# A pair-interaction tower on one core: the gathers' indices loaded alone and first, blocks within couples as plain steps, and one narrower pair chunk per half

**Profiler page.** How to read it: one execution, slowest core, us unless ns; L and a number is a source line. 1 busy time by engine, 2 the same in 40 slices (tenths; PEclk the granted TensorE clock), 3 DMA queues, 4 the chain that set the end, 5 groups by cost and what they waited for, 6 DMA issues and landing times.

```text
span 234.4 us, 4616 instructions
## 1 busy us (share of the span) xinstructions
PE 221.6 (95%) x1532; PEld 132.1 (56%) x1532; DVE 173.3 (74%) x160; ACT 122.1 (52%) x880; POOL 115.2 (49%) x126
## 2 busy tenths in 40 slices
PE   7798797999999999999999989999999999999996
PEld 7676555554554555554665446464544746564583
DVE  0902565589999789988898970989999999597020
ACT  2011001004969953997759433949893692785121
POOL 1777777777777777777777777760000000000000
PEclk9999999999999999999999999999999999999999
DMA  5715731433499825444337141333232200000000
GB/s 180 296 29 171 239 113 29 132 107 112 119 303 370 298 69 177 114 120 125 106 66 257 28 120 23 112 122 95 89 108 76 89 0 3 1 0 3 0 0 0
DMA packets 10857, 25.79 MB, mean 110 GB/s; under 512 B 3154, under 2 KB 3794, under 8 KB 10707
## 3 DMA queue, kind: packets, MB, share of 16 engines
q1 hardware_dynamic: 6706, 20.53, 25.4%
q0 software_dynamic: 3840, 3.94, 8.0%
q10 hardware_dynamic: 288, 1.05, 1.4%
HBM read 25.50 MB, written 0.00 MB: 109 GB/s over the span
## 4 chain that ended last, share of the span: by engine, by line
PE 76%; POOL 10%; issue 5%; DMA 4%; DVE 3%; ACT 3%; DVEq 0%
PE ps L683 27%; PE ps L698 15%; PE ps L669 15%; POOL emb L449 10%; PE ps L707 5%; PE ps L676 3%; PE ps L642 3%; PE ps L753 3%; PE ps L763 3%; DMA ids_and_rows<-in_ids 2%; DMA emb<-in_tbl,ids_and_rows 2%; ACT row_prod L482 1%; DVE prod L551 1%; PE ps L771 1%; DVE row_sums L556 1%
## 5 line engine op out<-in xcount | busy, mean ns | idle before, releaser
L449 POOL DMA_INDIRECT emb<-in_tbl,ids_and_rows x120 | 114.5, 954 | 41.0 <-issue 36.3
L551 DVE TENSOR_TENSOR prod<-ps,et 128x1024 f32<-128x1024 f32 x80 | 95.0, 1216 | 33.5 <-PE ps L683 33.3
L482 ACT ACTIVATE row_prod<-row_prod 128x64 f32<-128x64 f32 x416 | 99.4, 244 | 2.5 <-DVE row_prod L534 2.4
L683 PE MATMUL ps<-et,kw 64*128 64x256 f32 x640 | 83.6, 389 | 3.5 <-issue 2.1
L683 PEld LDWEIGHTS ps<-et,kw 64*128 64x128 f32 x640 | 60.2, 186 | 38.4 <-issue 35.3
L482 ACT ACTIVATION_READ_ACCUMULATOR row_prod<-row_prod 128x1 f32 x416 | 79.2, 190 | 0.0
L534 DVE TENSOR_TENSOR row_prod<-ps,emb 128x1024 f32<-128x1024 f32 x40 | 48.6, 1215 | 3.3 <-PE ps L669 3.2
L669 PE MATMUL ps<-kw,et 64*128 64x512 f32 x160 | 42.6, 608 | 0.2 <-DVE prod L551 0.2
L698 PE MATMUL ps<-prod,sel 128*32 128x512 f32 x336 | 41.0, 599 | 0.0
L467 ACT ACTIVATE et<-ps 128x256 f32<-128x256 f32 (+1 forms) x21 | 9.9, 470 | 46.2 <-PE ps L642 46.2
L698 PEld LDWEIGHTS ps<-prod,sel 128*32 128x32 f32 x336 | 8.9, 109 | 22.8 <-issue 14.5
(11 more groups left out here) (39 smaller groups left out, 87.1 us busy)
## 6 DMA issues: line engine op xcount, KB each, us to landing
kw<-in_k_chunks SPq DMA_DIRECT2D x32, 512.0 KB, 3.5
emb<-in_tbl,ids_and_rows POOLq DMA_INDIRECT x120, 2.5
w_sb<-in_w_t SPq DMA_DIRECT2D x1, 1536.0 KB
w_sb<-in_w SPq DMA_DIRECT2D x2, 512.0 KB
pij<-in_ids_t ACTq DMA_DIRECT2D x1, 512.0 KB, 5.0
emb<-in_lookup_tables ACTq DMA_DIRECT2D x1, 512.0 KB, 7.2
emb<-in_lookup_tables SPq DMA_DIRECT2D x1, 512.0 KB, 7.3
w1d_raw<-in_w_dense SPq DMA_DIRECT2D x1, 256.0 KB
```

The source lines that it names most:

```text
L449: pool.indirect_dma_start(emb[:, bt, (2 * c + x) * D:(2 * c + x + 1) * D], None, tables[f], bass.IndirectOffsetOnAxis(ids_sb[:, f, bt:bt + ...
L482: last = nc.scalar.activation(pairs, pairs, ACT.Copy, accum_out=row_sums[:, h * HBT + STEPS[h][i][4], row:row + 1])
L551: nc.vector.tensor_tensor(to, t, e, ALU.mult).then_inc(prod_ready, 1)
L683: last = nc.tensor.matmul(t[:, jj, x * HB:(x + 1) * HB], kw[own, (own_at + x) * P:(own_at + x + 1) * P], et[own, n, cols(h)], start=True, ...
```

**Starting point.**

| what | before |
|---|---|
| median of 3 runs | 236.57 us (234.9 to 236.77) |
| the profiled execution: time, span of the trace | 236.42 us, 234.4 us |
| busy in the span: TensorE, VectorE, ScalarE, GpSimd | 95%, 74%, 52%, 49% |
| granted TensorE clock in the span | 1.00 |
| TensorE busy from 12 to 48 us | 30.7 of 36 us |
| TensorE busy from 48 to 110 us | 62.0 of 62 us |
| TensorE busy from 110 to 160 us | 47.9 of 50 us |
| TensorE busy from 160 to 215 us | 55.0 of 55 us |
| matmuls on the identity between the first couples (`KEEP_BUSY`) | 6.0 us |
| one-hot matmuls of the two looked-up couples | 8.68 to 15.8 us |
| median from issue to landing: one gather; a 512 KB chunk of weights; a table loaded whole | 2.5 us; 3.5 us; 7.2 us |
| VectorE, one multiply of a step | 1.22 us |

**Task.**

```python
e = jnp.stack([tbl_f[ids[:, f]] for f in range(32)], axis=1)   # 512 x 32 x 64
rows, cols = np.triu_indices(32, k=1)
p, q = e[:, rows, :], e[:, cols, :]
pij = jnp.einsum('bpe,dpe,bpd->bp', p, kernel, q)              # 512 x 496
z = pij @ W.T + b                                              # 256 wide
h = jnp.concatenate([z, dense_ctx], axis=1)
h = jnp.maximum(h @ W_top1 + b_top1, 0.0)                      # 512 wide
h = jnp.maximum(h @ W_top2 + b_top2, 0.0)                      # 256 wide
y = h @ W_top3
```

**Patch.**

- Loads: the gathers' indices (64 KB) are now a load of their own and the first of SyncE's queue; the indices of the lookup with the row numbers (640 KB, spread over the partitions ahead of time) come second in the same queue, in place of a broadcast load on ScalarE's queue. ScalarE waits for the gathers' indices before it issues its table.
- A "diags" step (the pairs within couples) now covers one quad of couples, not two, with the four 64x128 blocks of an ordinary step, half of each zero; there are 8 such steps in place of 4. VectorE multiplies all 128 partitions at once, not 64 twice.
- 21 blocks of fields are worked by rows in place of 20: 42 "rows" steps and 78 pair and singles steps, where there were 40 and 80; 64 steps in a half, where there were 62. Rows steps start earlier in the half, and VectorE reduces 17 of them in place of 14.
- The last fill of a half (12 or 10 steps) is packed: each 512-column sum is done as two 256-column sums, into neighbouring rows of the same strip, so the fill makes one chunk of `pij` and not two. A half has five chunks in place of six, and the last one, after the early part of `z`, is one in place of two.
- Fewer matmuls on the identity: 9 in place of 14 at the start, 12 in place of 22 between the first couples; chunks of weights are fetched 6 steps ahead in place of 16, couples 3 in place of 2; the first half's MLP has other places.

```diff
+LOOKUP_COLS = (2 * LOOKED_UP + 1) * HB
...
-CHUNK_LEAD = 16
+CHUNK_LEAD = 6
...
-ROW_BLOCKS = (((8, 1), (9, 1), (10, 1), (11, 1), (12, 1), (12, 2), (14, 2), (15, 1), (15, 2)),
-              ((6, 0), (7, 0), (8, 1), (9, 0), (9, 1), (10, 0), (12, 0), (12, 1), (13, 2), (14, 1), (14, 2)))
-
-ROW_FROM = (15, 4)
+ROW_BLOCKS = (((8, 1), (9, 1), (10, 1), (11, 1), (12, 2), (13, 1), (14, 1), (14, 2), (15, 1), (15, 2)),
+              ((4, 0), (7, 0), (8, 0), (9, 0), (10, 0), (10, 1), (11, 0), (12, 1), (13, 2), (14, 0), (15, 0)))
+
+ROW_FROM = (6, 0)
+ROW_RATE = (1.25, 1.35)
 ROW_SLOTS = 6
 ROW_PARTS = 4
 PART_STEPS = 1.0
 
-DVE_ROWS_AT = ((0, 3, 11, 15), (0, 2, 3, 7, 10, 12, 13, 14, 20, 21))
-
-WARM_UPS = 14
-
-KEEP_BUSY = {2: 6, 3: 6, 4: 4, 6: 6}
+DVE_ROWS_AT = ((0, 3, 5, 8, 13, 15, 18), (0, 1, 4, 6, 7, 11, 13, 17, 19, 20))
+
+WARM_UPS = 9
+
+KEEP_BUSY = {3: 5, 4: 3, 5: 4}
...
-MLP_AT = (1, 9, 28, 39, 42)
+MLP_AT = (12, 15, 26, 34, 36)
 NEAR = 8
-COUPLE_LEAD = 2
+COUPLE_LEAD = 3
...
-        steps.append(("singles", 4 * a + 3, 4 * a, at, 0))
-        if a % 2:
-            steps.append(("diags", 4 * a + 3, 4 * a - 4, at + 2, 0))
+        steps += [("singles", 4 * a + 3, 4 * a, at, 0), ("diags", 4 * a + 3, 4 * a, at + 2, 0)]
         at += 4
     merged, taken = [], 0
     for x, step in enumerate(steps):
         merged.append(step)
-        if x >= ROW_FROM[h] and taken < len(by_rows) and by_rows[taken][1] <= step[1]:
+        while taken < min(len(by_rows), (x - ROW_FROM[h]) * ROW_RATE[h]) and by_rows[taken][1] <= step[1]:
...
-def chunks_of(h):
-
-    rows = [(SUM_CHUNKS + c, min(P, ROWS[h] - c * P)) for c in range(-(-ROWS[h] // P))]
-    early = 2 * FILLS[h] - 2
-    return [(c, P) for c in range(early)] + rows + [(c, P) for c in range(early, early + 2)]
+def packed(h, f):
+
+    return len(SUMMED[h]) - f * FILL_STEPS <= FILL_STEPS // 2
+
+
+def sum_chunks(h, f):
+    return [(2 * f, P)] if packed(h, f) else [(2 * f, P), (2 * f + 1, P)]
+
+
+def row_chunks(h):
+
+    return [(SUM_CHUNKS + c, min(P, ROWS[h] - c * P)) for c in range(-(-ROWS[h] // P))]
+
+
+def early_chunks(h):
+
+    return [c for f in range(FILLS[h] - 1) for c in sum_chunks(h, f)] + row_chunks(h)
...
-    if kind == "diags":
-        return [(m + 2 * x, m + 2 * x + 1) for x in range(4)]
...
         for x, (m, n) in enumerate(groups_of(step)):
             at = (step[3] + x) * P
             for jj in range(2):
                 rows = slice(jj * D, (jj + 1) * D)
                 own = FIELD_ORDER[2 * n + jj]
-                for half, f in enumerate(fields_of(m)):
-                    out[rows, at + half * D:at + (half + 1) * D] = kernel_block(k, f, own)
+                if step[0] == "diags":
+                    own, other = fields_of((m, n)[jj])[::1 - 2 * jj]
+                    out[rows, at + (1 - jj) * D:at + (2 - jj) * D] = kernel_block(k, other, own)
+                else:
+                    for half, f in enumerate(fields_of(m)):
+                        out[rows, at + half * D:at + (half + 1) * D] = kernel_block(k, f, own)
...
-            sp.dma_start(ids_and_rows[:, :], ids).then_inc(ids_loaded, 16)
+            sp.dma_start(ids_sb[:, :, :], ids).then_inc(ids_loaded, 16)
+            sp.dma_start(lookup_sb, lookup_in).then_inc(lookup_in_loaded, 16)
...
-            act.dma_start(ids_all.rearrange("p f b -> p (f b)"), ids_t.broadcast_to([P, 2 * LOOKED_UP * HB])
-                          ).then_inc(lookup_ids_loaded, 16)
+
+            act.wait_ge(ids_loaded, 16)
             act.dma_start(tbl[:, 1], lookup_tables[1]).then_inc(tables_loaded[1], 16)
...
-            dve.wait_ge(lookup_ids_loaded, 16)
-            dve.wait_ge(ids_loaded, 16)
+            dve.wait_ge(lookup_in_loaded, 16)
...
-                to = prod[:, a % PROD_SLOTS, :, :].rearrange("p j (g b) -> p j g b", b=HB)
-                t = t.rearrange("p j (g b) -> p j g b", b=HB)
                 if kind == "diags":
-
-                    for half in range(2):
-                        own = slice(half * D, (half + 1) * D)
-                        e = et[own, m + half:m + 8:2, cols(h)].rearrange("p (g j) b -> p j g b", j=2)
-                        last = nc.vector.tensor_tensor(to[own], t[own], e, ALU.mult)
-                    last.then_inc(prod_ready, 1)
-                    return
-                pick = slice(m, m + 2) if kind == "pair" else slice(m, m + 3, 2)
-                e = et[:, pick, cols(h)].unsqueeze(1).broadcast_to([P, 2, 2, HB])
-                nc.vector.tensor_tensor(to, t, e, ALU.mult).then_inc(prod_ready, 1)
+                    e = et[:, m:m + 4, cols(h)].rearrange("p (g j) b -> p j g b", j=2)
+                else:
+                    pick = slice(m, m + 2) if kind == "pair" else slice(m, m + 3, 2)
+                    e = et[:, pick, cols(h)].unsqueeze(1).broadcast_to([P, 2, 2, HB])
+                nc.vector.tensor_tensor(prod[:, a % PROD_SLOTS, :, :].rearrange("p j (g b) -> p j g b", b=HB),
+                                        t.rearrange("p j (g b) -> p j g b", b=HB), e, ALU.mult).then_inc(prod_ready, 1)
...
-                elif kind == "diags":
-                    for x, couples in enumerate(groups_of(step)):
-                        for half, c in enumerate(couples):
-                            other = slice((1 - half) * D, (2 - half) * D)
-                            w_at = own_at * P + x // 2 * P + x % 2 * D
-                            last = nc.tensor.matmul(t[half * D:(half + 1) * D, x % 2, x // 2 * HB:(x // 2 + 1) * HB],
-                                                    kw[other, w_at:w_at + D], et[other, c, cols(h)],
-                                                    start=True, stop=True)
                 else:
                     for x, (m, n) in enumerate(groups_of(step)):
                         for jj in range(2):
                             own = slice(jj * D, (jj + 1) * D)
+                            right = (m, n)[jj] if kind == "diags" else n
                             last = nc.tensor.matmul(t[:, jj, x * HB:(x + 1) * HB],
                                                     kw[own, (own_at + x) * P:(own_at + x + 1) * P],
-                                                    et[own, n, cols(h)], start=True, stop=True)
+                                                    et[own, right, cols(h)], start=True, stop=True)
...
-                    last = nc.tensor.matmul(ps[STRIP * (x % 4):STRIP * (x % 4 + 1), ACC, :],
-                                            sel[:, STRIP - 2 - 2 * at:2 * STRIP - 2 - 2 * at],
-                                            prod[:, PRODUCTS.index((h, SUMMED[h][a])) % PROD_SLOTS, x % 2, :],
-                                            start=(at == 0), stop=(at == fill_steps // 2 - 1))
+                    of = prod[:, PRODUCTS.index((h, SUMMED[h][a])) % PROD_SLOTS, x % 2, :]
+                    groups = 2 if packed(h, f) else 1
+                    for g in range(groups):
+                        if groups == 2:
+                            place, moving, part = 2 * at + g, of[:, g * HB:(g + 1) * HB], slice(0, HB)
+                        else:
+                            place, moving, part = at, of, slice(0, 2 * HB)
+                        last = nc.tensor.matmul(ps[STRIP * (x % 4):STRIP * (x % 4 + 1), ACC, part],
+                                                sel[:, STRIP - 2 - 2 * place:2 * STRIP - 2 - 2 * place], moving,
+                                                start=(at == 0 and g == 0),
+                                                stop=(at == fill_steps // 2 - 1 and g == groups - 1))
...
-                    z_parts(h, chunks_of(h)[:-2], True, False)
+                    z_parts(h, early_chunks(h), True, False)
                 elif kind == "z_late":
                     pe.wait_ge(prod_ready, (h + 1) * N_STEPS)
                     pe.wait_ge(pij_ready, fill_taken(h, FILLS[h] - 1))
-                    z_parts(h, chunks_of(h)[-2:], False, True)
+                    z_parts(h, sum_chunks(h, FILLS[h] - 1), not early_chunks(h), True)
```

More of the change, by code:

```diff
@@ L264, in chunk_weights @@
     for step in STEPS[0]:
-        if step[0] == "diags":
-            for x, couples in enumerate(groups_of(step)):
-                for half, c in enumerate(couples):
[L270 to L273, removed]
         for x, (m, n) in enumerate(groups_of(step)):
@@ L288, in slot_pairs @@
         fill, at = divmod(a, FILL_STEPS)
-        for x, (m, n) in enumerate(groups_of(STEPS[h][i])[:2]):
+        for x, (m, n) in enumerate(groups_of(STEPS[h][i])):
             for jj in range(2):
-                row = (2 * fill + x) * P + STRIP * (2 * (a % 2) + jj) + 2 * (at // 2)
+                row = 2 * fill * P + STRIP * (2 * (a % 2) + jj)
+                row += 2 * (at // 2 * 2 + x) if packed(h, fill) else x * P + 2 * (at // 2)
                 if STEPS[h][i][0] == "diags":
-                    for half, c in enumerate(groups_of(STEPS[h][i])[2 * x + jj]):
-                        rows[row + half] = pair_index(*fields_of(c))
```

(29 more changed lines are left out.)

**Forecast.** Gathers were taken to bound the kernel up to 40 us, TensorE's work from 48 us. Gains of 2.7 us at the start, 0.4 us of TensorE work and 0.2 us of copy gave 233.3 us, between 229.5 and 240.5 us.

**Outcome.** The edit cost 0.72% of the run time.

| what | before | after |
|---|---|---|
| median of 20 runs each | 235.31 us | 237.44 us |
| ratio after to before | | 1.0072, 95% interval 1.0051 to 1.0094 |
| the profiled execution: time, span of the trace | 236.42 us, 234.4 us | 237.67 us, 235.5 us |
| granted TensorE clock over the span | 1.00 | 0.986 |
| TensorE busy | 221.6 us | 221.3 us |

What follows compares the result with a forecast made beforehand.

Steps and rivals of the forecast that it cites:

- gathers that start sooner: Kernel start: indices loaded first land in 2.5 us, so gathers start some 2.7 us sooner; counted as 2.7 us gained.
- 0.4 us less work for TensorE: TensorE's steps: -1.5 us from plain and diags steps, +2.1 rows, +1.0 sums, -2.0 pair chunks; sum -0.4 us.
- a copy shortened by 0.2 us: Last copy of sums: being shorter, it gives 0.2 us.
- stays about where it is: Lookup at the start: its tables landed at 8.4 us before; its timing was expected to stay about the same.
- the largest term of the forecast: Kernel start: the 2.7 us expected from loading the gathers' indices alone at the head of their queue.
- three more reductions: VectorE's row reductions: three more at 1.2 us each, counted as no loss because VectorE has slack.
- The narrow sums: Last fills: 44 wide sums become 88 narrow ones, taken at half the price each, as columns are the same.
- the rival of two sums in a row that can't overlap: Last fills: a narrow sum costs a wide one's 0.244 us, adding 10.7 us, ending at 244.0 us; no separate chance given.
- The gathers' indices: Kernel start: their small load, alone at its queue's head, should land about as a gather does, in 2.5 us.

**Why the prediction was wrong.**

The forecast was 233.3 us, 3.3 us below the kernel before: 2.7 us from gathers that start sooner, 0.4 us less work for TensorE, and a copy shortened by 0.2 us. Measured were 2.1 us more than before, at 237.44 us. (The forecast set out from 236.57 us, the median of three executions of the kernel before; beside the kernel after it took 235.31 us.) By stretches of the trace, the start was to give 2.7 us and the rest 0.6 us; the start lost 0.7 us and the rest 0.4 us.

**The main cause: the lookup ended 4.0 us later, at 19.85 us for 15.81, while the gathers began 3.2 us sooner.** The forecast said that the lookup (the one-hot matmuls that give the first two couples) "stays about where it is". It did not, and the later table and the five matmuls on the identity taken away at the start stood in the sum at nothing. ScalarE's table was now issued after the gathers' indices had landed (2.73 us, before: 1.16 us), behind 1.2 MB of SyncE's loads (64, 640 and 512 KB) and beside its first chunks, and took 7.7 us: it landed at 10.4 us and not at 8.4. With nine identity matmuls at the start in place of 14, TensorE was through with them at 5.7 us, had 0.65 us of lookup to do, and stood from 7.65 to 10.53 us. The granted clock fell to 0.50, that is to 1.2 GHz, within this stand and stayed there up to 15.8 us, and the rest of the lookup took 9.3 us where all of it had taken 7.1. The first pair step started at 21.32 us and not at 18.67, and by the time the first eight couples were worked the kernel was 0.7 us behind the one before, not ahead.

Two repairs show it, each alone. With the wait ahead of the table's issue taken away the first pair step came at 18.06 us, and the kernel took 0.9955 of the kernel before (0.9927 to 0.9982) in place of 1.0072 (1.0051 to 1.0094). With 24 identity matmuls in place of nine, and the table as late as ever, the clock stayed at full, the lookup took 6.7 us, the first pair step came at 18.70 us, and the kernel took 0.9951 (0.9926 to 0.9976). For the second repair the gain is 1.9 us by the spans and by the medians of the times, and 1.2%, 2.8 us, by the ratios: the kernel before took 235.31 us beside the kernel after and 236.53 us beside the repairs. The converse fits: the new loads put alone into the kernel before, with its 14 identity matmuls, changed its time by a factor of 1.0040 (0.9990 to 1.0091), though the loads held the largest term of the forecast. What an early table and 24 identity matmuls give together was not run.

That TensorE's clock has two levels, and that a TensorE left idle falls to the lower, is what the Trainium skill says in "TensorE: Matmul & The Clock Gate", Part 1, where it also describes matmuls that start at the low clock after each wait for a DMA. The trace agrees: 0.50 behind the stand, 1.00 ahead of it. The Trainium skill's "DMA: Bandwidth & Descriptors", Issuing engines are not separate DMA queues, says that loads of different engines interleave on the same 16 DMA engines. The runs agree: the same 512 KB table on the same queue took 4.0 us when it was issued first and 7.7 us when it was issued behind SyncE's loads.

**VectorE was taken to have slack.** The forecast gave it three more reductions and put them at nothing. It has slack over the span (75% busy), but not in the last 12 us of the first half, where two reductions behind each other now fall to it (from 108.4 us, 2.3 us), behind rows steps in fours; the kernel before had none there. From 108 to 120 us it was busy for 11.8 of 12 us and TensorE stood 2.4 us, not 1.1 as before, of it 1.4 us in two waits for VectorE; the stretch from the first eight couples to the half's end took 67.1 us and not 65.6, with the same work for TensorE (64.6 and 64.7 us busy). With 24 identity matmuls at the start and three of the reductions given to ScalarE the half ended 1.5 us sooner than with these matmuls alone, which shows the cause; the kernel as a whole then took 247.33 us, as VectorE waited 8.7 us for ScalarE and the clock fell to half twice.

**TensorE's work did not shrink.** The forecast summed it to 0.4 us less. Its busy time went from 221.6 to 221.3 us, near that sum, but by luck: the fewer identity matmuls took 4.0 us out of it, the slow lookup put 2.9 us in, and without both it rose by about 0.8 us. The sum took the busy time of each group for its price, though the groups overlap at their edges: those of the kernel before add up to 237.9 us, 16.3 us more than TensorE was busy. Which of the terms is off is not shown.

**What held.** The narrow sums: 0.124 us each, half of a wide one's 0.244, so the rival of two sums in a row that can't overlap, which would have ended at 244.0 us, did not come. The gathers' indices: landed at 2.7 us, and TensorE never waited for a gather again. The second half with the end was shorter too, 116.5 us for 117.6, but TensorE was busy in it for 114.2 us and 114.1 before, so the gain is 1.1 us less standing, among it a wait of 0.7 us for a copy of row sums that is gone, and not less work.

**What the forecast still lacks with the slow clock at the start repaired.** With 24 identity matmuls and chunks fetched 16 steps ahead the span was 232.8 us, 1.6 us below the traced kernel before: -2.0 us up to the first eight couples, +1.5 us to the half's end, -1.1 us behind it. The start is then worth 2.0 us, not 2.7, and VectorE eats most of it. By time it is 0.9978 of the kernel before (0.9953 to 1.0002), which took 235.40 us beside it, so a gain is not proved.

**What stays open.** Of the 20 executions of the kernel after, seven had a mean granted clock of 1.00, and their spans were still 235.0 us on the mean, those at 0.985 or 0.986 had 235.7 us. Only one execution has a trace, at 0.986, so how the start ran in those seven is not shown. With 24 identity matmuls the four executions, all at 1.00, had 233.6 us on the mean: so in the seven the recorded clock does not account for the 1.4 us between, and how the loss divides there between clock and wait stays open.

**What to carry to other kernels.**

Before counting what an earlier load brings, list every load that is now issued later or queued behind it, and ask which engine stands until it lands. Filler work for TensorE, and the waits it covers, belong together: here filler was taken away while a load moved back, and the kernel paid for the wait and then for the slow clock behind it. And "slack" of an engine is to be read in the stretch in which the change puts work on it, not over the span.

**What the runs showed of the hardware.**

A fall of the clock did not follow the length of the stand alone. With nine identity matmuls a stand of 2.0 us, with the table early, was followed by a granted clock of 0.50; with 14 identity matmuls, 0.65 us of lookup and a stand of 3.06 us, the traced execution kept 1.00, while other executions of the same kernel had means of 0.986 and 0.993. With 24 identity matmuls a stand of 1.2 us kept 1.00; with the rows steps in other bursts, at 96 us, the clock fell to 0.50 behind two stands of 1.0 and 1.1 us. Two sums in a row into the same strip of 32 rows cost no more by the column than sums into different strips: 0.124 us for 256 columns against 0.244 us for 512.
